# A fused two-layer decoder on one Trainium2 core: the differences of the sign recurrence computed by other engines

## The edit

The difference of half 0 is now made by TensorE in PSUM (`first_diff` on TensorE, onto `state_input(0)`), and ScalarE takes its Abs from PSUM with scale 2. For half 1 ScalarE copies -2 x input from PSUM into `dfb` (`neg_in`), GpSimd adds the state (`diff_done`), and ScalarE takes the Abs of that. VectorE's `first_diff` is gone. The product of the floors is issued as two halves of rows, one ahead of `weights_out(g-1, 1)` and one at the old place. The order of Sign, Abs and copy on ScalarE, and of the products and sums on GpSimd, is changed, and so are the semaphores that TensorE waits for.

```diff
--- before.py
+++ after.py
@@ -98,6 +98,7 @@
         "diag_done": ("q_done", 4),
         "rank_ready": ("consts", 6),
         "last_rows": ("lg_exp", 1),
+        "neg_in": ("z_abs", T),
         "ys_out0": ("ctx_in", 64),
         "fgb_ready": ("z_ready", B * PAIRS // 2 + 3),
         "f_mask": ("z_out", B * PAIRS // 2 + 3),
@@ -844,13 +845,24 @@
                 if g in (5, 7):
                     ln_factors(pool, 3, (g - 5) // 2)
                 d, f, r0 = dfb[g % 2], gb[g % 2], r0b[g % 2]
-                for h in range(2):
+
+                def signed(h):
                     pool.wait_ge(sem("sgn_done"), 2 * g + h + 1)
                     pool.wait_ge(sem("abs_done"), 2 * g + h + 1)
                     pool.tensor_tensor(later(f, h), later(f, h), later(d, h), ALU.mult).then_inc(sem("signed_done"), 1)
-                for h in range(2) if g < B - 1 else (1,):
+
+                def floors(h):
                     pool.wait_ge(sem("signed_done"), 2 * g + h + 3)
                     pool.tensor_tensor(later(f, h), later(f, h), later(r0, h), ALU.add).then_inc(sem("floor_done"), 1)
+
+                signed(0)
+                pool.wait_ge(sem("scan1_done"), 2 * g + 2)
+                pool.wait_ge(sem("neg_in"), on("neg_in", g + 1))
+                pool.tensor_tensor(later(d, 1), later(d, 1), later(r0, 1), ALU.add).then_inc(sem("diff_done"), 1)
+                if g < B - 1:
+                    floors(0)
+                signed(1)
+                floors(1)
             for c in (2, 3):
                 ln_factors(pool, 3, c)
 
@@ -1177,17 +1189,23 @@
                     ln_norm(act, 3, g - 6)
                 if g >= 2:
                     act.wait_ge(sem("scan2_done"), 2 * g - 2)
-                for h in range(2):
+
+                def state_sign(h):
                     act.wait_ge(sem("scan1_done"), 2 * g + h + 1)
                     act.activation(later(gb[g % 2], h), later(r0b[g % 2], h), ACT.Sign, bias=tiny[:, 0:1]).then_inc(sem("sgn_done"), 1)
+
+                state_sign(0)
+                act.wait_ge(sem("less_done"), g + 1)
+                act.activation(half(dfb[g % 2], 0), state_input(0), ACT.Abs, scale=2.0).then_inc(sem("abs_done"), 1)
+                act.wait_ge(sem("scan1_done"), 2 * g + 2)
+                act.activation(half(dfb[g % 2], 1), state_input(1), ACT.Copy, scale=-2.0).then_inc(sem("neg_in"), 1)
+                state_sign(1)
                 if g == 1:
                     decay_exp(1)
                 if g == 2:
                     decay_high(1)
                 act.wait_ge(sem("diff_done"), g + 1)
-                act.activation(half(dfb[g % 2], 0), half(dfb[g % 2], 0), ACT.Abs).then_inc(sem("abs_done"), 1)
-                act.wait_ge(sem("less_done"), g + 1)
-                act.activation(half(dfb[g % 2], 1), state_input(1), ACT.Abs, scale=2.0).then_inc(sem("abs_done"), 1)
+                act.activation(half(dfb[g % 2], 1), half(dfb[g % 2], 1), ACT.Abs).then_inc(sem("abs_done"), 1)
                 if g == 0:
                     decay_in(1, bank(3))
             def rows_T(c):
@@ -1811,11 +1829,6 @@
                     dve.tensor_tensor_scan(half(r0b[g % 2], h), half(Wb[g % 2], h), state_input(h), 0.0,
                                            ALU.mult, ALU.add).then_inc(sem("scan1_done"), 1)
 
-            def first_diff(g):
-                dve.wait_ge(sem("scan1_done"), 2 * g + 1)
-                dve.scalar_tensor_tensor(half(dfb[g % 2], 0), state_input(0), -2.0, half(r0b[g % 2], 0),
-                                         ALU.mult, ALU.add).then_inc(sem("diff_done"), 1)
-
             def floor_scan(g, h):
                 if g >= 2:
                     dve.wait_ge(sem("y1_done"), g - 1)
@@ -1848,7 +1861,6 @@
                     log_decays(1)
                 if g == 1:
                     decay_levels(1)
-                first_diff(g)
                 if g:
                     floor_scan(g - 1, 0)
                     if g == 1:
@@ -2426,9 +2438,9 @@
                 if g in (0, 4):
                     pe.wait_ge(sem("wu_done"), g // 4 + 1)
                 if g and h:
-                    pe.wait_ge(sem("abs_done"), 2 * g)
+                    pe.wait_ge(sem("neg_in"), on("neg_in", g))
                 elif g:
-                    pe.wait_ge(sem("diff_done"), g)
+                    pe.wait_ge(sem("abs_done"), 2 * g - 1)
                 for n in range(4):
                     last = pe.matmul(state_input(h)[:, n * S:n * S + S], dsel[g % 4][:, 4 * h + n, :], WUr[g // 4][:, 1, :],
                                      start=n % 2 == 0, stop=n % 2 == 1, skip_group_check=True)
@@ -2458,21 +2470,22 @@
                                          start=False, stop=False, skip_group_check=True)
                 last.then_inc(sem("y0_done"), 1)
 
-            def second_diff(g):
-                pe.wait_ge(sem("scan1_done"), 2 * g + 2)
+            def first_diff(g):
+                pe.wait_ge(sem("scan1_done"), 2 * g + 1)
                 for n in range(2):
-                    last = pe.matmul(state_input(1)[:, n * CH:n * CH + CH], less_half[:, :], half(r0b[g % 2], 1)[:, n * CH:n * CH + CH],
+                    last = pe.matmul(state_input(0)[:, n * CH:n * CH + CH], less_half[:, :], half(r0b[g % 2], 0)[:, n * CH:n * CH + CH],
                                      start=False, stop=True, skip_group_check=True)
                 last.then_inc(sem("less_done"), 1)
 
-            def floors_product(g):
+            def floors_product(g, rows=range(2)):
                 pe.wait_ge(sem("scan2_done"), 2 * g + 2)
-                for r in range(2):
+                for r in rows:
                     y = y_bank(g)[:, r * 128:r * 128 + 128]
                     for h in range(H1):
                         last = pe.matmul(y, rb[g % 2][:, h * S + r * 128:h * S + r * 128 + 128], wo1e[:, :],
                                          start=False, stop=h == H1 - 1, skip_group_check=True)
-                last.then_inc(sem("y1_done"), 1)
+                if r:
+                    last.then_inc(sem("y1_done"), 1)
 
             pe.wait_ge(sem("dsel_done"), 4)
             pe.wait_ge(sem("sel32_done"), 2)
@@ -2504,9 +2517,11 @@
                     states_product(g - 1)
                 if g in (1, 2):
                     busy(6 if g == 1 else 4)
-                second_diff(g)
+                first_diff(g)
+                if g >= 2:
+                    floors_product(g - 2, (0,))
                 if g == B - 1:
-                    pe.wait_ge(sem("diff_done"), B)
+                    pe.wait_ge(sem("abs_done"), 2 * B - 1)
                     for c in range(2):
                         ln_transpose(pe, 3, c)
                 if g:
@@ -2517,9 +2532,9 @@
                 if g == 1:
                     busy(3)
                 if g >= 2:
-                    floors_product(g - 2)
+                    floors_product(g - 2, (1,))
             def last_weights():
-                pe.wait_ge(sem("abs_done"), 2 * B)
+                pe.wait_ge(sem("neg_in"), on("neg_in", B))
                 for n in range(4):
                     last = pe.matmul(state_input(1)[:, n * S:n * S + S], dsel[(B - 1) % 4][:, 4 + n, :], WUr[1][:, 0, :],
                                      start=n % 2 == 0, stop=n % 2 == 1, skip_group_check=True)
```

## What the kernel has to compute

```python
def step(carry, inp):                       # one position; H = 8 heads, 128 features
    ln, nm, sg = carry
    a_t, b_t, vl_t, vs_t = inp
    ln = _stable_lse(a_t + ln, b_t)
    dec = a_t[..., None] + nm
    new = b_t[..., None] + vl_t[:, None, :]
    m = jnp.maximum(dec, new)
    ssum = sg * jnp.exp(dec - m) + vs_t[:, None, :] * jnp.exp(new - m)
    nsg = jnp.where(jnp.sign(ssum) == 0, 1, jnp.sign(ssum))
    nm = m + jnp.log(jnp.abs(ssum) + EPS)   # EPS = 1e-8: the floor
    y = (nsg * jnp.exp(nm - ln[..., None])).sum(-2)
    return (ln, nm, nsg), y
...
return y @ W_o.T
```

## Where the time went without the edit

| | us |
|---|---|
| median of 3 runs | 950.77 |
| the profiled execution | 949.47 |
| its span | 947.3 |
| TensorE busy | 887.5 |
| VectorE busy | 784.7 |
| ScalarE busy | 554.5 |
| GpSimd busy | 418.8 |

### One profiled run, no edit

One profiled execution on the slowest core, in us unless ns is written; L12 is line 12 of the kernel. 1 busy time (PEld: TensorE's weight loads), 2 busy tenths in 40 slices (PEclk: granted clock), 3 DMA queues, 4 the chain that ended last, 5 costly groups with the idle time before them and its releaser, 6 DMA issues.

```text
span 947.3 us, 17266 instructions
## 1 busy us (share of the span) xinstructions
PE 887.5 (94%) x5277; PEld 729.2 (77%) x5277; DVE 784.7 (83%) x2055; ACT 554.5 (59%) x1315; POOL 418.8 (44%) x491
## 2 busy tenths in 40 slices
PE   6999999999998989998888999899999999999995
PEld 5888888888886578757666788776668888888883
DVE  4887888889987758638999999968699999999996
ACT  5666666666767554456864332466755655656555
POOL 6776766667765276375507578432710000000002
PEclk9999999999999799998988999999999999999998
DMA  8333323323226033511012220010056666666641
GB/s 308 119 104 106 111 90 114 110 92 126 92 70 209 2 77 100 77 45 28 18 47 91 90 82 8 1 67 2 11 159 176 183 182 179 174 175 173 179 139 44
DMA packets 47279, 98.45 MB, mean 104 GB/s; under 512 B 7137, under 2 KB 23585, under 8 KB 46194
## 3 DMA queue, kind: packets, MB, share of 16 engines
q1 hardware_dynamic: 44754, 92.64, 31.5%
q0 software_dynamic: 2464, 5.05, 2.8%
HBM read 75.25 MB, written 22.41 MB: 103 GB/s over the span
## 4 chain that ended last, share of the span: by engine, by line
PE 72%; DVE 11%; ACT 6%; issue 5%; POOL 3%; DMA 2%; DVEq 0%; SPq 0%; POOLq 0%; ACTq 0%
PE PS L2033 16%; PE PS L2035 15%; PE PS L2034 15%; PE PS L2104 5%; PE PS L2092 5%; PE PS L2116 3%; PE PS L2316 2%; DVE rb L1830 2%; PE PS L2330 2%; DVE keep L1811 2%; DMA W<-w3s 1%; POOL rs L459 1%; DVE dfb L1816 1%; PE PS L2255 1%; DVE PS L1799 1%
## 5 line engine op out<-in xcount | busy, mean ns | idle before, releaser
L459 POOL TENSOR_TENSOR rs<-ms,neghalf 128x4 f32<-128x4 f32 (+1 forms) x28 | 26.0, 929 | 275.8 <-DVE nm L453 275.7
L707 POOL TENSOR_TENSOR P<-P,rl 128x256 f32<-128x256 f32 (+1 forms) x128 | 104.3, 835 | 71.7 <-DVE rl L1346 71.7
L1273 ACT ACTIVATE FG<-PS 128x512 f32<-128x512 f32 x112 | 66.9, 597 | 93.4 <-PE PS L2035 93.4
L941 ACT ACTIVATE P<-P,mn 128x128 f32<-128x128 f32 (+1 forms) x256 | 112.6, 444 | 0.4 <-DVE mn L1339 0.4
L2033 PE MATMUL PS<-XTh,W 128*128 128x512 f32 x256 | 100.7, 393 | 1.7 <-DMA W<-w3s 0.9
L2035 PE MATMUL PS<-XTh,W 128*128 128x512 f32 x256 | 99.9, 390 | 0.0
L2034 PE MATMUL PS<-XTl,W 128*128 128x512 f32 x256 | 99.8, 390 | 0.0
L2016 DVE TENSOR_TENSOR FU<-FG,PS 128x512 f32<-128x512 f32 x112 | 77.0, 688 | 17.8 <-ACT FG L1273 5.6
L1339 DVE CUSTOM_DVE_ANT_0 P<-PS,cmask 128x128 f32<-128x128 f32 (+1 forms) x256 | 75.9, 352 | 18.8 <-issue 18.5
L1999 DVE TENSOR_TENSOR FHL<-FH,FHH 128x512 fp32r<-128x512 f32 x128 | 89.8, 701 | 0.9 <-ACT FHH L1259 0.9
L948 ACT ACTIVATE Uh<-PS 128x512 fp32r<-128x512 f32 x64 | 38.3, 598 | 82.1 <-PE PS L2035 82.0
(11 more groups left out here) (471 smaller groups left out, 2576.5 us busy)
## 6 DMA issues: line engine op xcount, KB each, us to landing
GI<-coef SPq DMA_DIRECT2D x56, 256.0 KB, 4.2
GW<-coef SPq DMA_DIRECT2D x56, 256.0 KB, 4.0
w3s<-WS SPq DMA_DIRECT2D x32, 384.0 KB, 2.6
W<-w3s SPq DMA_DIRECT2D x32, 384.0 KB, 3.3
Wb<-decay SPq DMA_DIRECT2D x7, 1024.0 KB, 4.6
WR<-in_w SPq DMA_DIRECT2D x32, 192.0 KB, 2.6
WR<-in_w SPq DMA_DIRECT2D x16, 256.0 KB, 2.9
w12f<-WS SPq DMA_DIRECT2D x16, 256.0 KB, 2.1
```

The costliest lines, as they stand in the source:

```text
L707: last = pool.tensor_tensor(v, v, f, ALU.mult)
L941: last = act.activation(P[:, slot, c:c + w], P[:, slot, c:c + w], ACT.Exp, scale=-1.0, bias=mn[:, par, q:q + 1], accum_out=ls[:, par, q:q ...
L1273: act.activation(FG[:, k % 2, :], bank(4 + k % 2), ACT.Silu).then_inc(sem("fg_done"), 1)
```

## Measured

Slower: a run takes 1.3% more time than it did.

The changed kernel takes 962.79 us (median of 7 runs, 960.71 to 964.55), the kernel before 950.08 (8 runs, 947.94 to 952.08). The ratio is 1.0132, with a 95% interval of 1.0115 to 1.0148: 1.3% slower. The forecast was 964.0 with a range of 957 to 970. The profiled execution of the changed kernel took 961.72 us, its span 959.7.

What follows compares the result with a forecast made beforehand. VectorE was taken to pace the rounds before (13.41 us), a ring of queue waits after (13.55). Terms 7.0 + 0.5 + 6.2 + 0.1 = +13.8 us gave 964.6 on the median, stated as 964.0, range 957 to 970.

Steps and rivals of the forecast that it cites:

- stall of batch 1: Batch 1: ScalarE's decay exponentials queue behind TensorE's difference, so VectorE's scan of the decays starts late; +5.0 us.
- both, to batch 2's weights: Batches 1 and 2: ScalarE's rounding copy also queues behind the difference, so VectorE's weights start late; +9.0 us in all.
- start of the states product of batch 2: TensorE, batch 2: the states product starts later than before; +7.0 us, bounds +6.2 and +9.0.
- The ring: Steady rounds: states product, difference, Abs, GpSimd's product and addition, last Abs and copy out wait in turn; 13.55 us a round.
- The clock in the ring: Steady rounds: TensorE's clock falls after waits of 1.3 us; 0.8 us a round taken, bounds nothing and 1.56.
- the rival at 969: Steady rounds: TensorE's clock falls every round, on the ring alone, and once more in the tail; +5 us; chance 0.13.
- The catch-up behind batch 2: Behind batch 2: the states product follows its weights sooner than before, so +9.0 us shrinks to +7.0.
- Batch 7: Norm, transposes and weights queue behind GpSimd's five pieces; 26.2 us from batch 5's states product to batch 6's second floor scan, +6.2.
- The end: After batch 6's second floor scan: a 0.35 us wait goes, GpSimd is about 0.5 late; +0.1 us, bounds -0.4 and +1.5.
- GpSimd beside VectorE: Shared SBUF interfaces: only small shifts and the last floors could be slowed, within 1.5 us in all.
- The first claim: VectorE loses L1816, 1.1 us a round; 8.9 us over eight batches is the most the edit can give.
- throughput decides: Rival: rounds close below 12.3 us, TensorE paces them and the stalls of batches 1, 2 and 7 are hidden; 944 us; chance 0.05.

Runs made afterwards that it cites:

- e1: Changed kernel with ScalarE's copy of a finished batch moved from behind the last Abs to ahead of it: 966.58 us, ratio 1.0178.
- e5: Changed kernel without GpSimd's addition of half 1, the Abs taken of -2 x input alone: 950.47 us, ratio 1.0004.
- e8: e4 with the small layer-norm shifts (L453, L454) moved to GpSimd and batch 7's copy out left behind the last Abs: 949.13 us, ratio 0.9981.
- e3: Changed kernel with GpSimd's norm factors of batch 7 moved into batch 6, ahead of its last product and sum: 959.13 us, ratio 1.0093.
- e6: Kernel before without VectorE's difference of half 0, the Abs taken of the state instead: 946.93 us, ratio 0.9964.
- e11: e6 with the small layer-norm shifts moved from VectorE to GpSimd: 943.00 us, ratio 0.9911.
- e4: Changed kernel with the moves of e1, e2 and e3 together: 954.95 us, ratio 1.0054.
- e9: e8 with TensorE making batch 7's difference of half 1 and running batch 0's floors product whole: 949.59 us, ratio 0.9976.
- e12: Changed kernel with the copy out ahead of the last Abs as in e1, but behind it in batch 7: 968.17 us, ratio 1.0176.
- e2: Changed kernel with ScalarE's decay exponentials (batch 1) and rounding copy (batch 2) moved ahead of the first Abs: 954.15 us, ratio 1.0051.
- e7: Changed kernel with the floors product put back in one piece, behind the next inputs: 964.87 us, ratio 1.0158.

## Looking back

### Why the prediction held, and where its steps missed

The direction, the mechanism and the place of each wait came out as forecast; the rows of after show VectorE idle in batches 1, 2, 3 to 6 and 7 and TensorE ahead of the states product, with the releasers that it named. That the sum came within a microsecond is in part luck, as its misses have both signs. The sizes, on places moved by the 1.26 us:

| step | predicted | measured | from |
|---|---|---|---|
| stall of batch 1 | +5.0 | +3.1 | L1771 at 513.52, 511.70 before |
| both, to batch 2's weights | +9.0 | +7.1 | L1781 at 533.17, 527.32 before |
| start of the states product of batch 2 | +7.0 | +6.7 | 539.24, 533.83 before |
| from there to batch 5's | +0.5 | -1.0 | 41.66 us, 42.62 before |
| batch 5's to the floor scan of batch 6 | +6.2 | +5.7 | 25.76 us, 20.04 before |
| from there to the end | +0.1 | +1.4 | 16.49 us, 15.05 before |
| sum | +13.8 | +12.9 | recurrence |

*The ring* was right: 13.39 us measured, 13.55 summed. e1 opens it at one point of one queue and rounds of 12.0 and 13.0 appear; e5 shortens it by GpSimd's piece and they do too; e8, with the shifts out of the way, has 12.0 throughout.

*The clock in the ring* was wrong. 0.8 us a round was set aside for falls after an idle piece of 1.3 us; four waits of 1.35 to 1.37 us came, and the granted clock stayed 1.00 from 542 to 620. The first ring, 14.87 us (539.24 to 554.11), did lose 1.5, as its states product still ran at the low clock that batch 2's long waits had left (0.61 from 538 to 542). So this term should have been once 1.5, not three times 0.8. Nearly the same idling, 1.33 us, had preceded a fall before: the length of one idle piece does not decide. The Trainium skill, "TensorE: Matmul & The Clock Gate", Part 1: The HAM clock gate, has activity as what releases the throttled state; the strict reading of it, a fall in every round, was the rival at 969, and these rounds speak against it, while the low clock behind the waits of 7.18 us in batch 1 and 3.42 in batch 2 and in the last product, behind 3.79, agrees with it. Behind the wait of batch 7, 2.72 us, no fall came.

*Batches 1 and 2*: the mechanism was right, the +5.0 too large by 1.9. The difference of batch 1 was taken to start at 509.36 as before; it started at 506.22, since TensorE's states product ran at the high clock, which the prediction had only as a bound. This is not the change's doing: e1, whose code is the same up to there, ran it at the low clock, and so did e5; in both L1771 starts 4.7 us later than before, close to the forecast's +5.0. The catch-up behind batch 2 was put at 2.0 us and was 0.9, once the 0.5 us that L1781 took more than before is counted. The two misses nearly cancel in the 6.7.

*Batch 7* was right within half a microsecond (25.76 us against 26.2). VectorE waits 5.52 us there, and e3 and e5 take it down to 2.58 and 2.32, each by removing a link that the sum had.

*The end* was mis-sized, with a wait that the prediction had nearly at nothing: the last floors gained 1.6 and the wait ahead of them 0.35, but GpSimd was 2.30 us late for the last scan, not 0.5, and the last product took 3.21 us at the low clock instead of 2.05. A gain of the first two and a loss of the last two make the +1.4; the upper bound of +1.5 just held.

*GpSimd beside VectorE* was allowed 1.5 us in all. In after that was enough, as GpSimd's pauses fell together with the shifts. As a bound for this program it was wrong: the two shifts alone take 8.5 us in e6, and their moving to GpSimd (e11 against e6, e8 against e4) takes the long rounds away. The Trainium skill, "SBUF — State Buffer", Who interferes with whom, has the port that the two share as an exclusive lock held for a whole instruction, which the ends at 555.99 and 558.29 in e4 agree with.

*The first claim*, that the edit can give at most 8.9 us, held: e6 gives about 3 us of the 8.9 in the median, and e11, which moves the shifts as well, about 7.

The rival *throughput decides* at 944 needs what e8 has, rounds of 12.0. But e8 is at 949.1: the rounds alone are not enough, since the waits of batches 2 and 7 stay. What between 949 and 944 could still be had by mending batches 2, 3 and 7 together was not settled; e9 mended one and broke another.

### What to carry to other kernels

Before an operation is moved off a busy engine, follow the queue of the engine that receives it: whatever stands behind the new instruction waits with it, and if another engine needs one of those for the next batch, there is a ring, whose length is the sum of its links and not the busy time of any engine. Move all that is not needed by that link ahead of the wait (here that gave back two thirds of the recurrence's loss, by four moved lines). And before a wait is removed, look at what runs cheaply because of it: here a pause of GpSimd kept two tiny operations of VectorE out of its way.

### What the runs showed of the hardware that was not expected

A VectorE TENSOR_SCALAR over 128x4 from and to SBUF, 0.16 us by itself, took up to 2.39 us beside GpSimd; it ended where a 2.35 us GpSimd instruction ended, twice in a row in e4, e6 and e12. Two other small ones from and to SBUF just ahead of it (statistics over 128x128 and their aggregate) kept 0.46 and 0.30 us beside the same GpSimd instructions. L1781, two inputs in SBUF, took 2.90 us in after beside GpSimd's addition and 0.68 in e2, with GpSimd idle. The last floors (L1876 in after) took 1.75, and 3.37 before and 3.36 in e11. It works the other way as well: GpSimd's last sum, 2.35 us elsewhere, took 3.26 in after beside VectorE's sum, and 3.21 before beside VectorE's last floors. The scans with one operand in PSUM took 2.25 to 2.29 us in every kernel, beside GpSimd or not.

Idle pieces of the same length came with either clock. TensorE kept the high clock through four waits of 1.36 us, while in the kernel before it fell behind one of 1.33. In batch 7 the transposes (L473) started behind an idle piece of 2.72 us in after and took 1.09 us, with a granted clock of 1.00 from 604 to 610; in e2 they started behind 2.71 us and took 1.97, with 0.53 from 599 to 606. It lost the high clock after 2.75 (e4, e12), 3.51 (e1) and 3.79 us (the last product of after). In e7 a floors product at 563.64 took 5.47 us, with 0.50 granted from 564 to 566, though no idle piece since 540 had been longer than 0.55 us. What sets the difference was not found out.
